# Cross-attention on eight cores: the weight product moved ahead of the projections, the audio statistics moved into the text projection, and two parameter rows copied to PSUM

## The chip, the cores and the metric

The kernel runs on all 8 cores of one Trainium2 chip. Each core computes two of the 16 batches with the same program and its own copy of the weights; the cores exchange nothing. The metric is the device time of the slowest core in microseconds (us).

## The reference, cut to what matters

```python
text_p  = x @ W_text + b_text             # x: (16, 512, 512)
audio_p = ctx @ W_audio + b_audio         # ctx: (16, 512, 384)
Q = layer_norm(text_p, g1, beta1)
K = layer_norm(audio_p, g2, beta2)
alpha = softmax(Q @ K.T / sqrt(512))
H = (alpha @ audio_p) @ W_out + b_out
out = layer_norm(H + x, g_out, beta_out)
```

Everything is float32. layer_norm takes mean and variance over the last axis (512) with an epsilon of 1e-5.

## The kernel before, in words

Every product is made of three TensorE passes: each operand is cut into a rounded part (`_hi`) and a rest (`_lo`), and hi·hi, hi·lo and lo·hi are added up in PSUM. ScalarE makes most `_hi` parts, VectorE most `_lo` parts, GpSimd some of them. There are eight PSUM banks of 128x512: `S[0..3]` and `R[0..3]`.

The mean over the hidden axis is taken out of the weights and the biases ahead of the products (`w_mean`, `b_mean`), so a projection leaves centred rows and a layer norm needs only the sum of squares. `W_audio @ W_out` is multiplied once into `wv` (the "weight product": 36 matmuls), so that the last product is (probabilities @ context) @ wv. A row `res_row` = `b_out + b_audio @ W_out` is added to the residual x; the sum `res_parts` that it needs is made on VectorE from `wo_in` (`res_part`, L825 to L831).

The work of one side (text or audio) and one batch is: project, add the bias (`add_bias`), square (`square`), add the four chunks of squares to one (`add_square`), sum over partitions on TensorE (`sum_squares`, L295), variance on ScalarE, power of -0.5 on GpSimd (`inverse_deviation`, L935), transpose it back on TensorE (`spread`, L303), scale (`norm`, L695), then `normed_hi` (L469) and `normed_lo` (L702). `scores(b, t)` starts on chunk k when `normed_lo` of chunk k of both sides is made. Then come the row maximum (`score_max`), the exponential, the transposes of the probabilities (`transpose_probs`, L330), `probs_ctx`, `output` and the last layer norm.

The order of the work is written out by hand, one list for each engine, tied by semaphores. Every engine goes through its list in order. On TensorE before: text projection of batch 0, audio projection of batch 0, weight product (with the statistics of the text side inside it), text projection of batch 1, scores of batch 0, audio projection of batch 1, transposes, `probs_ctx`, outputs, scores of batch 1, and so on. Eleven small matmuls on a tile of ones (`WARM_UP`, L352) run ahead of the data. GpSimd adds `res_row` to the residual of batch 0 and then to that of batch 1 (`add_residual`, L947, four instructions each), and cuts the rests `c_lo` of the context rows (L940).

SyncE issues all loads in order: text weights and x columns, audio weights and context columns, then `w_audio_t` and `w_out`; then loads which wait until their buffer is free. For batch 1 the last tile of rows is done in two halves. The final rows are scaled by `go_row` (by GpSimd in `scale1`, L971, by VectorE for the last tile in `scale_last`, L767) and finished by `finish1` (L772) with `be_row`; both rows lie in SBUF.

## Time and profile before

| | us |
|---|---|
| median of 2 runs (134.45 to 135.1) | 134.77 |
| the profiled execution | 134.88 |
| its span (first to last instruction) on the slowest core, core 0 | 132.4 |
| spans of the other cores | 128.6 to 132.2 |
| TensorE busy on core 0 | 119.0 (90%) |
| VectorE, ScalarE, GpSimd busy | 92.0, 79.8, 57.3 |

The time of an execution is about 2.5 us more than the span of its slowest core: what lies around the program is in the one and not in the other. TensorE is busy nine tenths of the span, the other engines less; each figure is an average over stages with different limits.

### The profile page before, as it was taken

The page shows a single profiled execution, that of the slowest core. Times are in us where ns is not written, and L with a number is a line of the kernel's source. Part 1 is how long each engine was busy: PE and PEld are TensorE (multiplying, and loading weights), DVE is VectorE, ACT ScalarE, POOL GpSimd, SP SyncE. Part 2 cuts the span into 40 slices and gives each one's busy share as a digit, 9 for nine tenths or more (in the row PEclk, how much of TensorE's full clock was granted, in tenths as well). Part 3 has the DMA queues.
Part 4 walks back from the last instruction along what each step waited for, and adds up shares of the span by engine and source line. Part 5 has one row for each costly group of instructions (what it writes and reads, how often), then busy time and mean ns, then how long its engine had stood idle before and what let it go on. Part 6 is the DMA issues. An engine that isn't in the chain of part 4 may idle for free.

```text
span 132.4 us, 1653 instructions; the slowest of 8 cores (128.6 to 132.4 us)
## 1 busy us (share of the span) xinstructions
PE 119.0 (90%) x559; PEld 98.3 (74%) x559; DVE 92.0 (69%) x155; ACT 79.8 (60%) x160; POOL 57.3 (43%) x56
## 2 busy tenths in 40 slices
PE   6549999999999999989999999999999999999500
PEld 7437788888888787768889888888888888888400
DVE  0268859999999989994756742699944593225970
ACT  4046525998789799935249962491082964675700
POOL 2000000120778130399970333969459202966920
PEclk9965899999999999999999999999999999999965
DMA  2699999409988270000420000000002200031245
GB/s 93 105 345 318 311 325 326 161 0 268 288 207 266 49 282 0 0 0 0 139 98 0 5 0 0 0 0 2 0 5 79 79 0 0 0 115 43 79 105 133
DMA packets 5911, 14.00 MB, mean 106 GB/s; under 512 B 784, under 2 KB 1552, under 8 KB 5520
## 3 DMA queue, kind: packets, MB, share of 16 engines
q1 hardware_dynamic: 5760, 13.78, 34.1%
q10 hardware_dynamic: 144, 0.13, 0.4%
q8 instruction: 4, 0.07, 0.2%
q14 instruction: 3, 0.02, 0.1%
HBM read 11.81 MB, written 2.10 MB: 105 GB/s over the span
## 4 chain that ended last, share of the span: by engine, by line
PE 69%; DVE 15%; DMA 5%; issue 4%; ACT 3%; DVEq 1%; SPq 0%
PE bank L240 46%; PE bank L262 17%; DMA xT_in<-in_x_cols 5%; PE bank L330 3%; DVE kT_lo L702 2%; PE bank L295 2%; DVE cT_lo L652 2%; DVE qT_lo L702 2%; DVE q_raw L695 2%; DVE wv_lo L783 1%; ACT wv_hi L584 1%; DVE xT_in L772 1%; DVE q_squares L689 1%; DVE res_parts L829 1%; PE bank L303 1%
## 5 line engine op out<-in xcount | busy, mean ns | idle before, releaser
L930 POOL TENSOR_TENSOR q_squares<-q_squares 128x512 f32<-128x512 f32 x3 | 3.9, 1299 | 31.6 <-ACT q_squares L460 31.6
L479 ACT ACTIVATE probs<-bank,s_bias 128x512 f32<-128x512 f32 x8 | 5.5, 687 | 17.0 <-DVE s_bias L710 17.0
L240 PE MATMUL bank<-pT_hi,c_hi 128*128 128x512 f32 x36 | 14.5, 401 | 0.0
L240 PE MATMUL bank<-pT_hi,c_lo 128*128 128x512 f32 x36 | 14.1, 391 | 0.0
L240 PE MATMUL bank<-pT_lo,c_hi 128*128 128x512 f32 x36 | 14.0, 390 | 0.0
L240 PE MATMUL bank<-kT_hi,qT_hi 128*128 128x512 f32 x32 | 12.7, 396 | 0.0
L240 PE MATMUL bank<-kT_lo,qT_hi 128*128 128x512 f32 x32 | 12.5, 391 | 0.0
L240 PE MATMUL bank<-kT_hi,qT_lo 128*128 128x512 f32 x32 | 12.5, 390 | 0.0
L940 POOL TENSOR_TENSOR c_lo<-c_in,c_hi 128x384 fp32r<-128x384 f32 x8 | 10.0, 1282 | 1.3 <-ACT c_hi L443 1.3
L708 DVE TENSOR_REDUCE s_max<-bank 128x1 f32<-128x512 f32 x8 | 5.5, 686 | 5.9 <-PE bank L240 5.9
L930 POOL TENSOR_TENSOR k_squares<-k_squares 128x512 f32<-128x512 f32 x3 | 3.9, 1288 | 13.0 <-ACT k_squares L460 13.0
L702 DVE SCALAR_TENSOR_TENSOR kT_lo<-k_raw,cols,kT_hi 128x512 fp32r<-128x512 f32 x8 | 8.5, 1084 | 0.6 <-ACT kT_hi L469 0.6
L262 PE MATMUL bank<-xT_hi,wt_hi 128*128 128x512 f32 x16 | 5.5, 471 | 3.4 <-ACT wt_hi L450 3.4
L652 DVE TENSOR_TENSOR cT_lo<-bank,cT_hi 128x512 fp32r<-128x512 f32 x6 | 4.1, 688 | 6.3 <-ACT cT_hi L443 6.3
L443 ACT ACTIVATE xT_hi<-xT_in 128x512 fp32r<-128x512 f32 x8 | 4.7, 620 | 6.2 <-DMA xT_in<-in_x_cols 6.2
L240 PE MATMUL bank<-wv_hi,cT_hi 128*128 128x512 f32 x21 | 8.4, 398 | 0.0
L240 PE MATMUL bank<-wv_hi,cT_lo 128*128 128x512 f32 x21 | 8.3, 394 | 0.0
L240 PE MATMUL bank<-wv_lo,cT_hi 128*128 128x512 f32 x21 | 8.3, 394 | 0.0
L240 PEld LDWEIGHTS bank<-pT_hi,c_lo 128*128 128x128 f32 x36 | 6.8, 188 | 1.5
L240 PEld LDWEIGHTS bank<-pT_lo,c_hi 128*128 128x128 f32 x36 | 6.8, 188 | 1.3
L443 ACT ACTIVATE cT_hi<-bank 128x512 fp32r<-128x512 f32 x6 | 3.6, 595 | 7.0 <-PE bank L240 7.0
L240 PEld LDWEIGHTS bank<-pT_hi,c_hi 128*128 128x128 f32 x36 | 6.8, 188 | 1.3
(146 smaller groups left out, 347.2 us busy)
## 6 DMA issues: line engine op xcount, KB each, us to landing
c_in<-in_ctx_rows SPq DMA_DIRECT2D x2, 768.0 KB, 7.3
q_raw<-in_w_text SPq DMA_DIRECT2D x4, 256.0 KB, 7.0
xT_in<-in_x_cols SPq DMA_DIRECT2D x4, 256.0 KB, 7.2
probs<-in_w_out SPq DMA_DIRECT2D x4, 256.0 KB, 9.1
xT_in<-in_x_cols SPq DMA_DIRECT2D x1, 1024.0 KB, 10.0
y<-in_x_rows SPq DMA_DIRECT2D x1, 1024.0 KB, 10.2
xT_in<-in_x_rows SPq DMA_DIRECT2D x1, 1024.0 KB, 5.9
out_rows<-y SPq DMA_DIRECT2D x4, 256.0 KB, 2.7
```

Of the source, the lines that this page charges most:

```text
L240: last = nc.tensor.matmul(psum, l, r, start=(k == 0 and n == 0), stop=(k == chunks - 1 and n == 2))
L262: last = nc.tensor.matmul(side.banks[0][c][:, :], l, r, start=(k == 0 and n == 0), stop=(k == side.chunks - 1 and n == 2))
L295: last = nc.tensor.matmul(side.stat[:, t:t + 1], side.squares[:, 0, t * P:(t + 1) * P], ones[:, 0:1], start=True, stop=True)
L330: last = nc.tensor.transpose(S[j][:, t * P:(t + 1) * P], probs[:, t, j * P:(j + 1) * P], ident[:, :])
L443: nc.scalar.activation(hi, whole, ACT.Copy).then_inc(made, 1)
L479: nc.scalar.activation(probs[:, t, :], S[t][:, :], ACT.Exp, scale=SCALE, bias=s_bias[:, t:t + 1], accum_out=p_sum[:, t:t + 1]).then_inc(s_ ...
L652: nc.vector.tensor_tensor(lo, whole, f(hi), ALU.subtract).then_inc(made, 1)
L695: nc.vector.scalar_tensor_tensor(out=side.raw[:, c, :], in0=side.raw[:, c, :], scalar=cols[:, side.g, c:c + 1], in1=side.stat[:, :], op0=A ...
L702: nc.vector.scalar_tensor_tensor(out=side.lo[:, c, :], in0=side.raw[:, c, :], scalar=cols[:, side.beta, c:c + 1], in1=f(side.hi[:, c, :]), ...
L708: nc.vector.reduce_max(s_max[:, t:t + 1], S[t][:, :], AX.X).then_inc(s_smax, 1)
L930: nc.gpsimd.tensor_tensor(side.squares[:, 0, :], side.squares[:, 0, :], side.squares[:, c, :], ALU.add).then_inc(side.added, 1)
L940: nc.gpsimd.tensor_tensor(lo, whole, f(hi), ALU.subtract).then_inc(made, 1)
```

## The change: what it does

- Order of the loads and of the start: `w_audio_t` and `w_out` are loaded first, then the audio side with `cols`, then the text side, then the three parameter rows. TensorE does the weight product first, by passes over the three banks in place of bank by bank, then the audio projection, then the text projection of batch 0, then that of batch 1. The warm-up is 9 matmuls in place of 11.
- Sum of squares and spread of the audio side of batch 0 are inside the text projection (before its chunks 2 and 3); those of the text side are inside the text projection of batch 1; those of the text side of batch 1 are after the first and second chunk of the audio projection. In batch 1 the audio side's spread comes after half of `probs_ctx(0, 2)` where it came before all of it.
- ScalarE takes the row means of the audio weights and of `wv` with the accumulated sum of a copy; VectorE keeps those of the text weights.
- All sums of squares' chunks are added on VectorE; before, GpSimd did 6 of 12. VectorE also does the bias of some more chunks.
- `w_out` lands in `y0`, which holds the rows of batch 0 later: their load now waits for `res_part`, and `res_part` moves to after `score_max(0, 3)`. `res_row` is made during `probs_ctx(0, 1)`.
- The x columns of batch 1 come in four loads in place of one.
- ScalarE copies `go_row` and `be_row` to `S[0]` and `S[1]` near the end; `finish1` and `scale_last` read them there. The last outputs are made tile by tile, and `finish1` of tile 0 and of tile 1 comes earlier in VectorE's list.

```diff
-    WARM_UP = 11
+    WARM_UP = 9
...
-        wo_in, waT_in = probs, c_in
+        wo_in, waT_in = y0, c_in
...
+        go_psum, be_psum = S[0], S[1]
...
+            for k in range(KH):
+                sp.dma_start(waT_in[:, k, :], w_audio_t[k * P:(k + 1) * P, :]).then_inc(s_waT_in[k], DMA)
+                sp.dma_start(wo_in[:, k, :], w_out[k * P:(k + 1) * P, :]).then_inc(s_wo_in[k], DMA)
...
+            sp.wait_ge(s_resparts, KH)
             sp.dma_start(y0[:, :, :], x_rows[0, :, :].rearrange("p (t h) -> p t h", t=T)).then_inc(s_x_in[0], DMA)
...
+            def wv_product():
+
+                for k in range(KH):
+                    for n in range(3):
+                        if n == 0:
+                            pe.wait_ge(s_waThi, k + 1)
+                            pe.wait_ge(s_wohi, k + 1)
+                        elif n == 1:
+                            pe.wait_ge(s_wolo, k + 1)
+                        else:
+                            pe.wait_ge(s_waTlo, k + 1)
+                        for i in range(KD):
+                            l, r = tile(i, waT_hi, waT_lo, wo_hi, wo_lo)(k)[n]
+                            last = nc.tensor.matmul(S[i][:, :], l, r, start=(k == 0 and n == 0),
+                                                    stop=(k == KH - 1 and n == 2))
+                            if k == KH - 1 and n == 2:
+                                last.then_inc(s_wvmm, 1)
...
+            def residual_row():
+
+                pe.wait_ge(s_ones_r, 1)
+                pe.wait_ge(s_resphi, 1)
+                pe.wait_ge(audio.biased, 2 * KH)
+                nc.tensor.matmul(R[3][:, :], ones_r[:, :], res_parts_hi, start=True, stop=False)
+                pe.wait_ge(s_resplo, 1)
+                nc.tensor.matmul(R[3][:, :], ones_r[:, :], res_parts_lo, start=False, stop=True).then_inc(s_resmm, 1)
...
+            wv_product()
+            project_as_cut(audio, s_cThi, s_cTlo, s_wahi, s_walo,
+                           between=lambda k, n: (k, n) == (1, 1) and sum_biases())
...
+            def wv_bank_evicted(c):
+                if c < KD:
+                    pe.wait_ge(s_wvlo, c + 1)
+                else:
+                    pe.wait_ge(s_bmean, 1)
+
+            def audio_statistics(k, n):
+                if (k, n) == (2, 0):
+                    sum_squares(audio, 0)
+                elif (k, n) == (3, 0):
+                    pe.wait_ge(s_ident, 1)
+                    spread(audio, 0)
+
+            project_as_cut(text, s_xThi, s_xTlo, s_wthi, s_wtlo, wv_bank_evicted, audio_statistics)
+            pe.wait_ge(audio.biased, 1)
+            project1(text, 0, s_xTlo1, lo_last=True)
+            pe.wait_ge(audio.biased, 2)
+            project1(text, 1, s_xTlo1)
+            sum_squares(text, 0)
+            pe.wait_ge(audio.biased, 3)
+            project1(text, 2, s_xTlo1, ks=range(2))
             spread(text, 0)
+            project1(text, 2, s_xTlo1, ks=range(2, KH))
+            pe.wait_ge(audio.normed, KH)
+            project1(text, 3, s_xTlo1)
+            for t in range(T):
+                scores(0, t)
...
             probs_ctx(0, 0)
-            probs_ctx(0, 1, (0,))
+            probs_ctx(0, 1, (0, 1))
             pe.wait_ge(s_plo, T)
             sum_squares(audio, 1)
-            probs_ctx(0, 1, (1, 2, 3))
-            spread(audio, 1)
-            probs_ctx(0, 2)
+            residual_row()
+            probs_ctx(0, 1, (2, 3))
+            probs_ctx(0, 2, (0, 1))
+            spread(audio, 1)
+            probs_ctx(0, 2, (2, 3))
...
-            first_outputs(1)
-            output(1, 2)
+            for t in range(T - 1):
+                output(1, t)
...
+            def first_audio_hi(c):
+
+                act.wait_ge(s_wa[c], DMA)
+                nc.scalar.activation(wa_hi[:, c, :], wa_in[:, c, :], ACT.Copy, scale=-1.0 / H,
+                                     accum_out=w_mean[:, c:c + 1]).then_inc(s_wamean, 1)
+                act.wait_ge(s_cT0[c], DMA)
+                cut(cT_hi[:, c, :], cT_in[:, c, :], s_cThi)
+                act.wait_ge(s_wamean, c + 1)
+                nc.scalar.activation(wa_hi[:, c, :], wa_in[:, c, :], ACT.Identity,
+                                     bias=w_mean[:, c:c + 1]).then_inc(s_wahi, 1)
...
+            def rows_to_psum():
+
+                act.wait_ge(s_rows, 3 * DMA)
+                for i, row in enumerate((go_row, be_row)):
+                    act.wait_ge(s_pclo, done(1, KD, i))
+                    nc.scalar.activation(S[i][:, :], row[:, :], ACT.Copy).then_inc(s_rows_psum, 1)
...
             probs_ctx_lo(0, 0)
+            dve.wait_ge(s_rows, 3 * DMA)
+            dve.wait_ge(s_resmm, 1)
+            nc.vector.tensor_tensor(res_row[:, :], R[3][:, :], res_row[:, :], ALU.add).then_inc(s_res, 1)
+            probs_ctx_lo(0, 1)
             norm(audio, 1, 0)
-            probs_ctx_lo(0, 1)
-            for c in range(1, KH):
-                norm(audio, 1, c)
-            normed_lo(audio, 1, 0)
+            norm(audio, 1, 1)
             probs_ctx_lo(0, 2)
-            normed_lo(audio, 1, 1)
-            normed_lo(audio, 1, 2)
-            normed_lo(audio, 1, 3)
+            norm(audio, 1, 2)
+            norm(audio, 1, 3)
+            for c in range(KH):
+                normed_lo(audio, 1, c)
...
+            dve.wait_ge(s_rows_psum, 2)
+            finish1_whole(0)
             output_rows(1, 2)
-            finish1_whole(0)
+            finish1_whole(1)
             output_rows_last(0, LEFT, R[3])
             scale_last(0, LEFT)
             output_rows_last(1, RIGHT, S[3])
             scale_last(1, RIGHT)
-            finish1_whole(1)
             finish1_whole(2)
...
-            inverse_deviation(text, 1)
+            inverse_deviation(audio, 1)
             add_residual(0)
-            add_square(audio, 1, 1)
-            add_square(audio, 1, 2)
-            inverse_deviation(audio, 1)
             add_residual(1)
+            rstd0(0)
             for t in range(T):
                 rest(c_lo[:, t, :], c_in[:, t, :], c_hi[:, t, :], s_chi, done(1, T, t), s_clo)
-            rstd0(0)
```

## Rows read from the trace of the kernel before

**Rows 1.** The cores: span and mean granted clock of TensorE.

```profile
core 0: 132.4 us, clock 0.953
...
core 6: 132.2 us, clock 0.969
core 7: 128.6 us, clock 0.989
```

**Rows 2.** Timeline of TensorE on core 0, the start: start us, duration us, operation.

```profile
0.99 4.12 PE L352 MATMUL bank<-ones 128*128 128x128 f32 x22 [0.99 <-POOL ones L917]
8.55 2.04 PE L262 MATMUL bank<-xT_hi,wt_hi 128*128 128x512 f32 x4 [3.44 <-ACT wt_hi L450]
...
13.81 1.27 PE L262 MATMUL bank<-xT_hi,wt_hi 128*128 128x512 f32 x4
```

**Rows 3.** Core 0's chain that ended last, its first pieces: start, us, what.

```profile
1.18 5.96 DMA xT_in<-in_x_cols
...
7.16 0.63 ACT xT_hi L443
7.79 0.62 ACT wt_hi L450
```

**Rows 4.** Cores 7 and 6: TensorE's timeline, and core 6 by windows.

```profile
7.92 1.17 PE L262 MATMUL bank<-xT_hi,wt_hi 128*128 128x512 f32 x4 [1.87 <-ACT wt_hi L450]
...
27.31 1.17 PE L262 MATMUL bank<-cT_lo,wa_hi 128*128 128x512 f32 x4 [2.01 <-DVE wa_lo L666]
...
29.00:30.00 1.00, 1.00 (x4) 0.71 (x4) 1.00 (x2) 0.96 (x2) 0.00 (x0) 0.50 1.16 317
```

**Rows 5.** VectorE's groups by form: count, busy us, mean ns, idle before.

```profile
L783 DVE SCALAR_TENSOR_TENSOR wv_lo<-bank,wv_mean,wv_hi 128x512 fp32r<-128x512 f32 x3 | 2.2, 746 | 0.0
L829 DVE SCALAR_TENSOR_TENSOR res_parts<-probs,cols,res_parts 128x512 f32<-128x512 f32 x3 | 2.2, 743 | 0.0
```

**Rows 6.** Timeline of TensorE on core 0, 58 to 60 us.

```profile
58.80 0.39 PE L240 MATMUL bank<-kT_hi,qT_lo 128*128 128x512 f32 x1
59.89 1.02 PE L295 MATMUL bank<-ones,q_squares 128*128 128x1 f32 x8 [0.71 <-DVE q_squares L689]
```

**Rows 7.** Timeline of TensorE on core 0, 80 to 93 us.

```profile
80.23 0.95 PE L295 MATMUL bank<-ones,k_squares 128*128 128x1 f32 x8
...
83.22 0.60 PE L303 MATMUL bank<-ident,audio_rstd 128*128 128x128 f32 x4
...
90.62 0.39 PE L240 MATMUL bank<-kT_hi,qT_hi 128*128 128x512 f32 x1
...
92.69 0.39 PE L240 MATMUL bank<-kT_hi,qT_hi 128*128 128x512 f32 x1
```

**Rows 8.** Timeline of GpSimd and VectorE on core 0, 81 to 92 us.

```profile
81.55 1.02 POOL L935 TENSOR_TENSOR audio_rstd<-audio_var_eps,consts 128x4 f32<-128x4 f32 x1 [3.13 <-ACT audio_var_eps L464]
82.54 5.04 POOL L947 TENSOR_TENSOR xT_in<-xT_in,res_row 128x512 f32<-128x512 f32 x4
...
85.12 2.06 DVE L695 SCALAR_TENSOR_TENSOR k_raw<-k_raw,cols,bank 128x512 f32<-128x512 f32 x3
...
88.65 0.73 DVE L702 SCALAR_TENSOR_TENSOR kT_lo<-k_raw,cols,kT_hi 128x512 fp32r<-128x512 f32 x1
...
90.74 1.50 DVE L702 SCALAR_TENSOR_TENSOR kT_lo<-k_raw,cols,kT_hi 128x512 fp32r<-128x512 f32 x1
```

**Rows 9.** Timeline of core 0 at the end, 115 to 129 us.

```profile
115.65 0.39 PE L240 MATMUL bank<-wv_hi,cT_hi 128*128 128x512 f32 x1
...
124.80 1.26 POOL L971 TENSOR_TENSOR probs<-xT_in,go_row 128x512 f32<-128x512 f32 x1
...
125.17 1.17 DVE L767 TENSOR_TENSOR probs<-xT_in,go_row 128x256 f32<-128x256 f32 x1
...
126.09 0.66 POOL L966 TENSOR_TENSOR y_rstd<-y_var,consts 128x1 f32<-128x1 f32 x1
126.26 2.19 DVE L772 SCALAR_TENSOR_TENSOR xT_in<-probs,y_rstd,be_row 128x512 f32<-128x512 f32 x4
```

458 lines of the change are left out of this document (216 added, 242 removed).

## The prediction, made before the changed kernel ran

> **What bounds the kernel now.** I read the cores first. Core 0 is the slowest with 132.4 us, core 6 has 132.2 and core 7 only 128.6 [rows 1]. The program is the same on all, so some 4 us are decided by when data lands and by what TensorE's clock does, not by the amount of work.
>
> Then I read TensorE's timeline. From 8.55 us to the tail it has matmuls back to back, and it is the bound: nine 128x512 matmuls take 92.69 - 90.62 = 2.07 us, so one counts 0.23 us (the 0.39 us of a row overlaps its neighbours) [rows 7]. The change adds and removes no large matmul, so it can win or lose in four places only: the start, holes between matmuls, the clock, and the tail.
>
> The start: the warm-up ends at 5.11 and the first real matmul starts at 8.55 [rows 2]. The chain of waits says why: the x columns land at 7.14 (1.18 + 5.96), then ScalarE cuts them (0.63) and makes the weight part (0.62) [rows 3]. After this gap of 3.44 us the first 12 matmuls take 13.81 - 8.55 = 5.26 us where 12 x 0.23 = 2.76 would do: the clock is at 1.2 GHz, its lower level, and 2.5 us are lost [rows 2]. Core 7 starts after a gap of 1.87 us and does its first four in 1.17 us, at 2.4 GHz [rows 4]. But an early start isn't all: core 6 later waits 2.01 us for a rest of the audio weights (`wa_lo`), which is behind the text biases in VectorE's list, and after it the granted clock is 0.50 for a stretch [rows 4].
>
> The holes after that: on core 0 one of 59.89 - 59.03 = 0.86 us, where the chunks of squares of the text side of batch 1 are added too late, by GpSimd in turn with VectorE [rows 6].
>
> The tail: from the end of `probs_ctx` at 115.65 to VectorE's last instruction at 126.26 + 2.19 = 128.45 are 12.8 us [rows 9]; the last store takes the rest to 132.4.
>
> **The change part by part.** *Start.* The first pair to land is now `w_audio_t` chunk 0 (192 KB) and `w_out` chunk 0 (256 KB) in place of 256 + 256 KB. The chain behind the second landing has one ScalarE instruction less, as both parts are plain cuts and the first can be made before the second lands: 0.62 less [rows 3]. How much earlier the second pair lands isn't in the trace: between nothing (what stalls the second transfer stays) and about 3 us (it follows its predecessor by its own length). I take 0.5, near the first end, for the second load stays second in the queue. TensorE then starts at 8.55 - 1.1 = 7.45. The warm-up now ends at 0.99 + 4.12 x 9/11 = 4.36, a gap of 3.1 us, nearer to core 0's 3.44 than to core 7's 1.87 [rows 2, 4]; so I count the same slow stretch as before and no gain from it. Start: **-1.1** (-0.6 to -3.6, and 2.5 more if the clock stays up).
>
> *First third.* The audio projection now needs its data 36 matmuls (8.3 us) after the start, and the text projection 36 more after that. Means of the audio weights move to ScalarE (a copy with a sum, one more instruction for each of three chunks), which at this time has slack: TensorE needs 2.76 us for a chunk, ScalarE under 2.1 (three instructions of about 0.63 [rows 3]). The hole that core 6 has disappears, as no biases stand in front of the audio rests any more. `wv` must leave `S[0..2]` before the text projection may start; two passes of three ScalarE instructions and three VectorE ones, 6 x 0.63 + 0.7 = 4.5 us, against 8.3 us of audio projection. No cost. The statistics of the audio side (bias, squares, six VectorE instructions of 0.66) have 24 matmuls of cover and need about 5 of 5.5 us. No cost, but little slack (0 to 0.3). Six additions of squares move from GpSimd to VectorE, which is not late where they now stand.
>
> *Text side of batch 0.* Between its sum of squares and its spread are 6 matmuls, 1.4 us plus the switch. Variance on ScalarE (0.3) and the power (1.02 in [rows 8], 1.5 at most) need 1.4 to 1.9. A wait of **+0.4** (0 to 0.6). After it VectorE needs 8 x 0.66 = 5.3 us until `normed_lo` is complete, TensorE has 27 matmuls (6.2 us) until its last chunk is needed: no wait.
>
> *Text side of batch 1.* All three additions are now on VectorE, and 9 matmuls of the audio projection stand ahead of the sum of squares, with scores behind them. I count VectorE's list up from the first score: it is done about 1.5 us before TensorE gets there. The hole is gone: **-0.9**. On core 0 a further quarter of a microsecond of waiting for `xT_lo` in the middle of the text projection of batch 1 goes too: **-0.2**. `res_part` (4 instructions, 2.5 us) now stands ahead of `norm(text, 1)` and the rows of batch 0 wait for it in SyncE's queue, with the rows of batch 1 behind them. Both loads have 12 us until GpSimd takes them; the cover is the audio projection, the transposes and `probs_ctx`. Nothing.
>
> *Audio side of batch 1: a new stall.* Call R the end of the spread. Before: R = 83.6, the first score of batch 1 at 90.62, its fourth chunk at 92.69 [rows 7], so VectorE has 9.1 us from R to `normed_lo` of chunk 3. After: only 6 matmuls of `probs_ctx` and 18 of `output` are left behind the spread, 24 x 0.23 = 5.7 us, and the fourth chunk comes at R + 7.75. VectorE: two norms (0.68 each [rows 8]), a wait for `probs_ctx(0, 2)` and its `hi` until R + 2.2, its `lo` 0.65, two norms: R + 4.2. Then four `normed_lo`. One takes 0.73 alone, but 1.50 where GpSimd works beside it [rows 8]: with both vector inputs in SBUF it starts when GpSimd's instruction has ended. A norm with one input in PSUM takes 0.68 beside `add_residual`: not held up. And GpSimd is busy throughout: `res_row` is now ready only 1.4 us after the sum of squares, and then come both `add_residual`, 8 x 1.26 = 10.1 us [rows 8], until about R + 7.8 with nothing in the way. The two engines take turns: one GpSimd instruction (1.27) and the part of the VectorE one that holds the port (0.43) are 1.7 us a turn. So `normed_lo` of chunks 0 to 3 is made at about R + 5.8, 7.5, 9.2 and 9.9; TensorE asks for them at 5.7, 6.4, 7.1, 7.75. It ends 2.1 us late: **+2.1**. Bounds: 0.4, if GpSimd were out of step or done (four at 0.67 from R + 4.9 to 7.6 and a late first one), and 2.9, if the first meets a full instruction and all four take a turn. I take 2.1 by the rows' turn.
>
> The Trainium skill (*SBUF — State Buffer*, "Who interferes with whom") says that a VectorE instruction with two SBUF inputs and a GpSimd one that reads SBUF exclude each other for the whole instruction, whoever comes first. By a mere sharing of the port the four would overlap and the stall be near the lower bound; by that rule it is the turn above, and the trace agrees (1.50 for 0.73).
>
> *Tail.* One after another, tile 0 is complete after 9 matmuls in place of 15, so VectorE starts about 1.2 us earlier; the last chunk of `pcT_lo` has 6 matmuls of cover in place of 12: +0.1 (0 to 0.3). The right half's `scale_last` takes 1.17 because GpSimd's L971 runs from 124.80 to 126.06 [rows 9]; with `go_psum` it has one SBUF input and takes about 0.4. `finish1` of tile 1 moves off the last stretch. The new path: last product 8.6 us after 115.65, half a row 0.5, square, sum and variance on ScalarE 0.9, power 0.66, two half finishes 0.85: about 11.8 in place of 12.8, with steps of 0.05 between. The copies to PSUM are two ScalarE instructions of 0.6 where ScalarE idles. Tail: **-1.0** (-0.4 to -1.4).
>
> Instructions with a PSUM operand take 746 ns, those with SBUF alone 743 [rows 5], so the operand itself costs nothing by the rows. The Trainium skill's cost table for VectorE (*VectorE: DVE Perf Modes*, "The TRN2 errata — SBUF-src ops pay a fixed extra latency per instruction") gives PSUM sources 62 cycles more at 0.96 GHz. By it the seven instructions would cost an estimated 0.45 us and the tail be worth half as much. Those rows speak against it.
>
> **Sum.** -1.1 + 0.4 - 0.9 - 0.2 + 2.1 + 0.1 - 1.0 = -0.6. The profiled execution took 134.88 with its span of 132.4; the median is 134.77, 0.1 less. 134.77 - 0.6 = 134.2; as every unsure term of the start can only help, I put it at **134.0**.
>
> **The rivals.** *Early start.* The second pair lands right behind the first: TensorE starts near 5, the clock stays up (-2.5) and -3.5 in place of -1.1. What comes back is waiting for the audio data, 1 to 2 us, since all transfers still have to pass. For it: core 7 shows a short gap with full clock [rows 4], and no small load (`cols`) is third in the queue any more. Against it: the load that is late is the second one, issued before `cols` [rows 3]. Time: 134.0 - 2.4 - 2.5 + 1.7 = 130.8.
>
> *No stall in batch 1.* GpSimd is through earlier or VectorE goes first. Then -2.1: 131.9. Against it are the four `normed_lo` of before, which do meet GpSimd [rows 8].
>
> *Slower: the stall pulls the clock down.* If the waits in the first score of batch 1 come to some 2 us without matmuls between, TensorE may fall to 1.2 GHz as core 6 did after its wait of 2.01 us: half speed from about 28.6 to 31.7, 1.5 us lost [rows 4]. With the stall at its upper bound (+0.8): 134.0 + 0.8 + 1.5 = 136.3. Against it: the waits of my count come in three pieces with 0.7 us of matmuls between, none longer than 1.1. It decides once a single piece grows to what core 6 had.
>
> *The change doesn't do what it says:* if the landing is no earlier and PSUM operands don't help, 0.5 + 0.6 come back: 135.1, inside the range.
>
> **How the numbers follow.** Forecast (133 to 135.2): 0.50. Early start: 0.20. No stall: 0.12. Clock falls: 0.12. Early start and no stall, 128.7: 0.04. Something else, to the slow side: 0.02. The likeliest gives 134.0. For 8 in 10 the range takes in the early start's 130.8 and most of the slower case: 130.4 to 136.1. A change of 2% (2.7 us) is about what a measurement of this kernel can tell from none: under 132.07 lie the early start, the two smaller cases and part of the third: 0.30; over 137.5: 0.05; between: 0.65.
>
> **What would show it.** TensorE's first matmul with `wo_hi` at 7.4 on the slow cores; granted clock 0.50 behind it; no wait at the sum of squares of the text side of batch 1; in the first score of batch 1 three waits for `kT_lo`, 2.1 us in all, with `kT_lo` at 1.2 us and more beside L947; in the tail half rows with `go_psum` at 0.4 and 11.8 us from the first output matmul of batch 1 to VectorE's end. The prediction is wrong if the start is before 6 on all cores, or if that score has no hole.

## The result

The changed kernel takes 1.038 times the kernel before, 95% interval 1.031 to 1.045: slower, by about 5 us. The prediction said 134.0 us, in a range of 130.4 to 136.1. The profiled execution of the changed kernel took 139.75 us, with a span of 137.3. (In many of its runs one die had a lower granted clock, which makes the median over all runs 147.8; they are left out of every comparison here.) A second measurement beside later experiments gave 1.037 (1.025 to 1.050).

**The profile after.** The cores first: the loss is not the same on all. Cores 1, 2, 5 and 6 take 131.2 to 133.3 us, which is about what cores took before [rows 1]; 0, 3, 4 and 7 take 134.7 to 137.3.

```profile
core 0: 137.0 us, clock 0.966
core 1: 131.9 us, clock 0.992
...
core 4: 137.3 us, clock 0.966
core 5: 131.8 us, clock 0.986
core 6: 131.2 us, clock 0.994
core 7: 134.7 us, clock 0.972
```

TensorE's timeline on core 4, the slowest, at the start. It answers to [rows 2].

```profile
5.06 0.95 PE L324 MATMUL bank<-pT_hi,c_hi 128*128 128x512 f32 x3
...
8.11 0.93 PE L324 MATMUL bank<-pT_hi,c_hi 128*128 128x512 f32 x3 [0.71 <-ACT pT_hi L458]
```

The first real matmul is at 5.06 in place of 8.55 and at full clock; on all eight cores it is between 4.86 and 5.82. So the start gave 3.5 us, three times what was predicted. The same engine from 23 to 35 us, the text projection:

```profile
23.41 0.87 PE L264 MATMUL bank<-xT_hi,wt_hi 128*128 128x512 f32 x3
28.31 0.49 PE L264 MATMUL bank<-xT_hi,wt_hi 128*128 128x512 f32 x1 [4.03 <-DVE b_mean L872]
30.05 2.05 PE L264 MATMUL bank<-xT_lo,wt_hi 128*128 128x512 f32 x4 [1.25 <-DVE wt_lo L710]
31.89 1.91 PE L264 MATMUL bank<-xT_hi,wt_lo 128*128 128x512 f32 x4
33.60 1.91 PE L264 MATMUL bank<-xT_hi,wt_hi 128*128 128x512 f32 x4
35.30 1.33 PE L264 MATMUL bank<-xT_lo,wt_hi 128*128 128x512 f32 x4
```

The fourth bank, `S[3]`, isn't free until `b_mean` is read from it: 4.03 us of waiting, 1.25 more for `wt_lo`, and after that groups of four matmuls start 1.7 to 1.8 us apart in place of 0.93: the clock is at 1.2 GHz, its lower level, and 12 matmuls take 35.30 - 30.05 = 5.25 us where 12 x 0.23 = 2.8 would do. Why is `b_mean`, one instruction of 0.15 us, late? VectorE's timeline on core 4:

```profile
23.60 0.67 DVE L702 TENSOR_REDUCE w_mean<-q_raw 128x1 f32<-128x512 f32 x1
24.31 0.15 DVE L704 TENSOR_SCALAR w_mean<-w_mean 128x1 f32<-128x1 f32 x1
27.31 0.69 DVE L702 TENSOR_REDUCE w_mean<-q_raw 128x1 f32<-128x512 f32 x1 [2.85 <-DMA q_raw<-in_w_text]
28.03 0.15 DVE L704 TENSOR_SCALAR w_mean<-w_mean 128x1 f32<-128x1 f32 x1
28.10 0.15 DVE L872 TENSOR_SCALAR b_mean<-bank 128x2 f32<-128x2 f32 x1
28.29 0.36 DVE L716 TENSOR_SCALAR bias_cols<-cols,b_mean 128x4 f32<-128x4 f32 x2
28.55 0.68 DVE L696 TENSOR_TENSOR xT_lo<-xT_in,xT_hi 128x512 fp32r<-128x512 f32 x1
```

It stands behind the mean of text weight chunk 3, and that chunk lands at 27.3 us, 14.7 after its issue at 12.54. The rests of chunk 0, which landed long before, stand behind it too. On cores 1, 2, 5 and 6 the chunk lands at 22.5 to 23.4 and TensorE doesn't wait for `b_mean`; on 0, 3, 4 and 7 at 26.1 to 27.3, and it waits 3.5, 3.0, 4.0 and 2.1 us.

The first score of batch 1 on core 4, TensorE, VectorE and GpSimd (it answers to [rows 7, 8]):

```profile
94.47 0.40 PE L240 MATMUL bank<-wv_hi,cT_lo 128*128 128x512 f32 x1
95.24 0.47 PE L240 MATMUL bank<-kT_hi,qT_hi 128*128 128x512 f32 x1 [0.36 <-issue]
...
96.89 0.50 PE L240 MATMUL bank<-kT_hi,qT_hi 128*128 128x512 f32 x1 [0.72 <-DVE kT_lo L758]
...
98.58 0.49 PE L240 MATMUL bank<-kT_hi,qT_hi 128*128 128x512 f32 x1 [0.73 <-DVE kT_lo L758]
...
93.26 5.92 DVE L758 SCALAR_TENSOR_TENSOR kT_lo<-k_raw,cols,kT_hi 128x512 fp32r<-128x512 f32 x4
...
87.02 5.05 POOL L1005 TENSOR_TENSOR y<-y,res_row 128x512 f32<-128x512 f32 x4
92.03 5.95 POOL L1005 TENSOR_TENSOR xT_in<-xT_in,res_row 128x512 f32<-128x512 f32 x4
```

This is the predicted stall: three pieces, counted from starts (0.23 us of steady spacing taken off) 0.54 + 0.89 + 0.89 = 2.3 us, on every core. Four `kT_lo` take 5.92 us beside GpSimd's additions, which stretch too (5.95 for 5.05). The first three `kT_lo` take 1.87, 1.77 and 1.77 us each, the fourth, when GpSimd is through, 0.74; the third starts 1.69 us after the second, the predicted turn of 1.7. The clock does not fall here.

The tail of core 4, VectorE, then the stores of the last rows (queue, count, size, median us from issue to landing); it answers to [rows 9].

```profile
131.72 0.48 DVE L818 SCALAR_TENSOR_TENSOR xT_in<-bank,p_inv,xT_in 128x256 f32<-128x256 f32 x1 [0.21 <-issue]
132.24 0.42 DVE L823 TENSOR_TENSOR probs<-xT_in,bank 128x256 f32<-128x256 f32 x1
...
133.81 0.87 DVE L828 SCALAR_TENSOR_TENSOR xT_in<-probs,y_rstd,bank 128x256 f32<-128x256 f32 x2 [0.48 <-POOL y_rstd L1021]
```

```profile
out_rows<-xT_in SPq DMA_DIRECT2D x1, 128.0 KB, 2.0
out_rows<-xT_in ACTq DMA_DIRECT2D x1, 128.0 KB, 2.2
```

The right half's scaling takes 0.42 us for 1.17, as predicted. The last stores land after 2.0 and 2.2 us; in the kernel before it was 3.5 and 3.6.

**Where the time went**, slowest core before (0) to slowest core after (4), by three marks on TensorE:

| stretch | before | after | difference |
|---|---|---|---|
| to the first real matmul | 8.55 | 5.06 | -3.5 |
| to the first score of batch 0 | 44.93 | 52.76 | +7.8 |
| to the first output product of batch 1 | 62.17 | 64.55 | +2.4 |
| to the end of the span | 16.75 | 14.93 | -1.8 |

The sum is +4.9 = 137.3 - 132.4. A wait costs a little more than the idle time in brackets. Counted from starts, as the stall above is, the two waits above are 4.2 + 1.5 = 5.7 of the 7.8, and four small ones 2.1 (`pT_hi` 0.9; `q_squares`, `text_rstd` and `b_sums` 0.4 each). The slow stretch of 2.5 us was there before too [rows 2]: it moved from the start to the text projection. What is left nearly cancels: matmuls a little further apart (0.233 us for 0.229 in the projections) against the two matmuls of `res_row`, which moved to the next stretch. That stretch has the stall of 2.3 and these two, 0.5, and no longer the hole of 0.9 [rows 6]. The last one has 0.5 from VectorE and 1.3 from the stores.

### The profile page after: what moved, and what is told of

Same layout as the page of the kernel before. It is cut to its first block, busy times and chain, and to the rows that moved or that the text cites. A ratio compares the mean times of both kernels' runs of the same rounds, so it can differ in the third digit from the quotient of the medians.

```text
span 137.3 us, 1656 instructions; the slowest of 8 cores (131.2 to 137.3 us)
## 1 busy us (share of the span) xinstructions
PE 121.7 (89%) x555; PEld 97.9 (71%) x555; DVE 93.9 (68%) x160; ACT 79.9 (58%) x162; POOL 47.1 (34%) x50
## 4 chain that ended last, share of the span: by engine, by line
PE 60%; DMA 11%; DVE 10%; SPq 8%; issue 3%; ACT 3%; POOL 2%; POOLq 0%; DVEq 0%
PE bank L240 43%; DMA q_raw<-in_w_text 11%; PE bank L264 10%; DVE kT_lo L758 3%; PE bank L299 3%; SPq L195 3%; PE bank L344 3%; SPq L196 2%; DVE k_raw L751 2%; PE bank L307 1%; SPq L191 1%; SPq L190 1%; DVE q_raw L727 1%; DVE q_squares L745 1%; POOL text_rstd L993 1%
## 5 line engine op out<-in xcount | busy, mean ns | idle before, releaser
L240 PE MATMUL bank<-kT_hi,qT_hi 128*128 128x512 f32 x32 | 12.8, 399 | 1.8 <-DVE kT_lo L758 1.4
L993 POOL TENSOR_TENSOR text_rstd<-text_var_eps,consts 128x4 f32<-128x4 f32 x2 | 2.7, 1330 | 27.2 <-ACT text_var_eps L491 27.2
L240 PE MATMUL bank<-pT_hi,c_hi 128*128 128x512 f32 x24 | 9.5, 394 | 0.0
L240 PE MATMUL bank<-pT_lo,c_hi 128*128 128x512 f32 x24 | 9.4, 391 | 0.0
L240 PE MATMUL bank<-pT_hi,c_lo 128*128 128x512 f32 x24 | 9.3, 390 | 0.0
L240 PEld LDWEIGHTS bank<-kT_hi,qT_hi 128*128 128x128 f32 x32 | 6.0, 188 | 4.5 <-DVE kT_lo L758 2.3
L751 DVE SCALAR_TENSOR_TENSOR k_raw<-k_raw,cols,bank 128x512 f32<-128x512 f32 x8 | 5.5, 743 | 3.9 <-PE bank L307 3.9
L496 ACT ACTIVATE qT_hi<-q_raw,cols 128x512 fp32r<-128x512 f32 x8 | 5.5, 717 | 4.3 <-DVE q_raw L751 4.3
L998 POOL TENSOR_TENSOR c_lo<-c_in,c_hi 128x384 fp32r<-128x384 f32 x8 | 7.9, 1020 | 0.0
L496 ACT ACTIVATE kT_hi<-k_raw,cols 128x512 fp32r<-128x512 f32 x8 | 5.5, 719 | 3.3 <-DVE k_raw L751 3.3
L264 PEld LDWEIGHTS bank<-xT_hi,wt_hi 128*128 128x128 f32 x16 | 3.4, 225 | 5.2 <-DVE b_mean L872 4.4
```

Of the source, the lines that this page charges most:

```text
L240: last = nc.tensor.matmul(psum, l, r, start=(k == 0 and n == 0), stop=(k == chunks - 1 and n == 2))
L264: last = nc.tensor.matmul(side.banks[0][c][:, :], l, r, start=(k == 0 and n == 0), stop=(k == side.chunks - 1 and n == 2))
L496: nc.scalar.activation(side.hi[:, c, :], side.raw[:, c, :], ACT.Identity, bias=cols[:, side.beta, c:c + 1]).then_inc(side.hi_made, 1)
L751: nc.vector.scalar_tensor_tensor(out=side.raw[:, c, :], in0=side.raw[:, c, :], scalar=cols[:, side.g, c:c + 1], in1=side.stats[b][:, :], o ...
L993: nc.gpsimd.tensor_tensor(side.rstd[:, :], side.var[:, :], consts[:, MINUS_HALF, :], ALU.pow).then_inc(side.rstd_made, 1)
L998: nc.gpsimd.tensor_tensor(lo, whole, f(hi), ALU.subtract).then_inc(made, 1)
```

## The experiments

Where several runs follow, each ratio is to the kernel before run beside it, as that took 134.9 to 136.1 us on different occasions. The occasions differ in TensorE's clock. In the profiles of `means_a`, `means_b`, `rows_late`, `gpsimd_order`, `tail_sbuf`, `before_swap`, `before_best` and `order_best` the granted clock is 0.81 on every core for 6.5 to 18 us, beginning between 13 and 23 us, whatever the kernel; the kernel before beside them took 135.9 to 136.1. No other profile here has such a stretch, and the kernel before took 134.9 to 135.1 beside them. A kernel that waits in this stretch anyway loses less by it, so ratios from different occasions compare only to about 1 us (136.0 - 135.0).

This is `rows_late`, core 6, from 20 to 28 us (window; busy time and instructions of TensorE, its weight loads, VectorE, ScalarE and GpSimd; granted clock, DMA share, GB/s):

```profile
20.00:28.00 8.00, 5.96 (x22) 4.38 (x21) 6.77 (x16) 4.18 (x8) 0.00 (x0) 0.81 0.38 145
```

**What holds the text projection up: VectorE's list or the landing?** `means_a` moves the means of the biases ahead of two means of text weights, `means_b` puts each mean just ahead of where it is needed.

```diff
 means_a
-            text_mean(2); text_mean(3)
             b_mean, centre_biases()
+            text_mean(2); text_mean(3)
 means_b
             text_mean(0)
+            b_mean, centre_biases()
             text_mean(1); wv_rest(0..2); first_text_lo(0); add_bias0(audio, 1..3)
+            text_mean(2)
             first_text_lo(1); add_square(audio, 0, 1..3)
+            text_mean(3)
             first_text_lo(2); first_text_lo(3)
```

> Edit: on VectorE the bias means and the centring of the biases stand ahead of the means of text weight chunks 2 and 3; nothing else moves. In the changed kernel TensorE waits 4.03 us on core 4 for b_mean in the fourth bank of the text projection, and then 1.25 us for wt_lo. Theory A (VectorE's whole list is held by the landing of text chunk 3 at 27.3 us, so everything behind it is late, not b_mean alone): the wait for b_mean goes, and the same time is waited at the next pass for xT_lo or wt_lo of chunk 0, which is still behind the means: first matmul of the second pass at 29 to 30 us on cores 0, 3 and 4 as before, the granted clock falls the same, 139 to 140.5 us, same as the changed kernel. Theory B (b_mean is the bottleneck): the hole goes and the clock stays up, 3 to 6 us less, 134 to 136.5.

> Edit: on VectorE the bias means are computed behind the mean of text chunk 0, and the means of text chunks 2 and 3 each stand just ahead of the chunk's rests, so that nothing of chunks 0 and 1, nor the audio biases, waits for the landing of chunks 2 and 3. Theory A (order of VectorE's list against a late landing): no wait for b_mean, second pass of the text projection at 24.5 to 25.5 us on all cores, no stretch at 0.50 clock from 28 to 35 us, slowest core down by 4 to 6 us: 134 to 135.5. Theory B (the transfers themselves are too late, whatever the order): TensorE waits as long, only later, at chunk 2 or 3: 138 to 140. The three waits in the first score of batch 1 (2.1 us) stay under both.

`means_a`: ratio 1.022 (1.012 to 1.031). No core waits for `b_mean` any more, but core 1, where chunk 3 landed at 26.7, shows what takes its place:

```profile
24.60 1.09 PE L264 MATMUL bank<-xT_hi,wt_hi 128*128 128x512 f32 x4
28.97 2.05 PE L264 MATMUL bank<-xT_lo,wt_hi 128*128 128x512 f32 x4 [3.28 <-DVE wt_lo L710]
30.81 1.91 PE L264 MATMUL bank<-xT_hi,wt_lo 128*128 128x512 f32 x4
```

All four banks go, and then the wait is at the next pass, with the clock down behind it: theory A. Theory A expected the changed kernel's time, though, and the ratio is lower. Part of this is the edit: here the second pass starts 2.3 us after the landing (28.97 - 26.7), in the changed kernel 2.75 (30.05 - 27.3). The chunk landed 0.6 us earlier in this run, and its clock was lower from 16 to 23 us; what each of these gave isn't shown. `means_b`: 1.018 (1.011 to 1.025). The wait for `b_mean` and the stretch at half clock behind it are gone, but only about half of the expected gain came. TensorE's waits on its slowest core, 5:

```profile
PE bank L282 <- ACT xT_hi L458: 2.0, 1, 2.0
PE bank L240 <- DVE kT_lo L758: 1.4, 2, 0.7
PE bank L324 <- ACT pT_hi L458: 1.3, 2, 0.9
```

So the order of the list was one fault, as theory A has it, and a part of theory B holds too: the projection of batch 1 then meets its own columns too early (`xT_hi`, 2.0). Core 5 also has 15 us at 0.81, where matmuls start 0.262 us apart for 0.229: by an estimate 15 x (1 - 0.229 / 0.262) = 1.9 us. So the shortfall may have two causes; no run parts them.

**Why do the text weights land late?** In `rows_late` the three broadcast rows are loaded where the kernel before loads them.

```diff
-            three broadcast rows           # right behind the text loads
             xT_in (batch 1), c_in, cT_in (batch 1)
+            three broadcast rows
```

> Edit: the three loads of rows broadcast to 128 partitions are issued behind the columns of batch 1, as in the kernel before, in place of right behind the text loads. In the changed kernel the cores move 165 to 215 GB/s from 14 to 20 us where the kernel before moves 304 to 326. Theory C (the broadcast loads, or their traffic on neighbouring cores, slow the text loads): rate back to 300 GB/s, text chunk 3 landed by 23 to 24 us on all cores in place of 26 to 27 on four of them, hole of 4 us down to under 1, 134.5 to 136.5. Theory D (the text loads are late because eight loads stand ahead of them and the rate dips whatever follows): chunk 3 lands at 26 to 27 us on the slow cores as now, 139 to 140.

1.013 (1.007 to 1.019), for 1.038. The times are 137.1 us and 139.7, and the lower clock will not have made the first shorter: this small edit gives back about 2.6 us or more, half of the loss. Chunk 3 has landed by 23.9 us on all cores, where it was 27.3 at the latest; on the slow cores it lands 1.3 us after chunk 2, in the changed kernel 3.2 to 4.8. Two cores still wait for `b_mean`; this is the longer wait, on core 6:

```profile
25.51 0.55 PE L264 MATMUL bank<-xT_hi,wt_hi 128*128 128x512 f32 x1 [0.86 <-DVE b_mean L872]
```

So the three rows that the change loads early are one cause of the late landing. They aren't the only one: three cores still move 189 to 191 GB/s from 14 to 20 us, and on them chunk 2 lands at 22.3 to 22.6, as late as before the edit. Which cores are slow is the clue. This is one pair of cores in the changed kernel (columns as above), first core 4, then core 5:

```profile
14.00:20.00 6.00, 5.78 (x27) 4.44 (x26) 4.30 (x10) 6.00 (x16) 0.00 (x0) 1.00 0.95 202
...
14.00:20.00 6.00, 5.93 (x27) 4.59 (x26) 5.17 (x13) 6.00 (x17) 0.00 (x0) 1.00 0.99 314
```

The pairs 0 and 1, 2 and 3, 4 and 5, 6 and 7 have 186 and 302, 324 and 203, 202 and 314, 309 and 198. In the eight traces of kernels with the changed order, 27 of 32 such pairs have exactly one core under 245 GB/s, now one and now the other. (The 165 to 215 GB/s that the expectation gives the changed kernel hold for four of its cores.) In the kernel before all cores have 279 to 321 in this window; there the x columns are loaded earlier, and from 8 to 14 us three of its four pairs are split: 236 and 356, 231 and 360, 217 and 362 (the pair 0 and 1 has 341 and 378). This is its pair 4 and 5:

```profile
8.00:14.00 6.00, 4.86 (x21) 3.38 (x20) 3.73 (x10) 2.49 (x4) 0.00 (x0) 1.00 0.96 231
...
8.00:14.00 6.00, 5.36 (x17) 4.38 (x18) 5.55 (x13) 3.61 (x6) 0.00 (x0) 0.72 1.04 360
```

**What makes a load slow?** The kernel before gave two cheaper tests: its second load of all, the x columns, is reached at 4.8 to 7.9 us, the second load of the changed kernel at 4.1 to 5.0. `before_cols` moves the small load behind the text loads, `before_swap` issues the x columns first.

```diff
 before_cols
-                    if side_first and c == 1:
-                        sp.dma_start(cols ...)
+                if side_first:
+                    sp.dma_start(cols ...)       # behind the loop over c
 before_swap
+                    if first: sp.dma_start(inp ...)
                     sp.dma_start(w ...)
+                    if not first: sp.dma_start(inp ...)
```

> Edit, to the kernel before: the load of the small columns is issued behind the four text pairs in place of third. It tests why the second load of the kernel before lands at 4.8 to 7.2 us and that of the changed kernel at 4.1 to 4.7. Theory E (the many small packets of the third load hold the second one up): the x columns of chunk 0 land by 4.5 on all cores, TensorE starts at 5.5 to 6 in place of 6.3 to 8.6, clock stays up, 131 to 133.5 us. Theory F (it is the source or size of the load, x columns in 8 KB rows against w_out in 2 KB rows): landing unchanged, same time.

> Edit, to the kernel before: of the very first pair of loads the x columns are issued first and the text weights second. The small load's place has been ruled out (before_cols). Theory F (a load of x columns lands later than one of weights, wherever it stands): x columns land at 5 us or later though issued first, the weights at 4 to 5. Theory G (whatever stands second lands late in the kernel before): x columns land at 3.4 to 4.1 as the weights did, and the weights at 5 to 7.

`before_cols`: 1.005 (1.001 to 1.008), x columns at 6.0 to 8.9 us; theory E falls. `before_swap`, a single run (137.9 us, where the kernel before took 136.1): issued first, the x columns are reached at 5.4 to 7.7 us on all cores, and the weights behind them at 6.1 to 9.0. Core 0, ScalarE and VectorE:

```profile
7.72 0.63 ACT L447 ACTIVATE xT_hi<-xT_in 128x512 fp32r<-128x512 f32 x1 [5.39 <-DMA xT_in<-in_x_cols]
...
8.64 0.69 DVE L661 TENSOR_REDUCE w_mean<-q_raw 128x1 f32<-128x512 f32 x1 [8.64 <-DMA q_raw<-in_w_text]
```

It is the load itself, as theory F has it. But the weights behind it are late too, where theory F had them at 4 to 5: the slow load holds up what is behind it. What differs is how it lies in memory: 128 pieces of 2 KB, each 8 KB from the next, where a chunk of weights is one piece of 256 KB. (The context columns lie in 2 KB pieces too, 6 KB apart. While they pass in the changed kernel, from 8 to 14 us, all cores have 288 to 316 GB/s.) The last experiments lay the columns out chunk by chunk; the computation is the same.

```diff
-                    sp.dma_start(inp[:, c, :], src[0, :, c * L:(c + 1) * L])
+                    sp.dma_start(inp[:, c, :], src[0, c * P:(c + 1) * P, :])
...
-        return a.reshape(n, P, r // P, d // P, P).transpose(0, 4, 3, 2, 1).reshape(n, P, (d // P) * r)
+        return a.reshape(n, P, r // P, d // P, P).transpose(0, 3, 4, 2, 1).reshape(n, d, r)
```

> Edit, to the changed kernel: x and context columns lie chunk by chunk in memory (a chunk is one piece of 256 KB, as of the weights) in place of 2 KB pieces 8 KB (6 KB) apart; the computation is the same. Theory H (the spread-out pieces are what is slow): the rate stays at 290 GB/s or more from 7 to 20 us on all cores, text weight chunk 3 lands by 23 to 24 us everywhere, the wait for b_mean is under 1 us, ratio to the kernel before 1.005 to 1.02. Theory I (eight cores reading at once are the limit, whatever the layout): some cores at 200 GB/s as before, chunk 3 at 26 to 27 us on them, ratio 1.03 to 1.04.

> Edit, to the kernel before: only the layout of the columns. From best_contig over before_best (0.9583 to 0.9765) the layout is worth 1.9% there; expected 0.978 to 0.984 of the kernel before, 132.0 to 132.8 us if that takes 134.9. TensorE starts at 5.6 to 6.5 on all cores, no stretch at the lower clock. If so the change costs 2% on the new layout too (changed_contig 1.001): the stall of 2.1 us and the waits of VectorE's order, less the tail. If it is above 0.99 the layout mostly helps the changed order.

`changed_contig`: 1.001 (0.998 to 1.005) for 1.038. The same pair of cores, 4 and then 5:

```profile
14.00:20.00 6.00, 5.82 (x27) 4.46 (x26) 4.59 (x10) 5.68 (x16) 0.00 (x0) 1.00 0.96 283
...
14.00:20.00 6.00, 6.00 (x29) 4.78 (x28) 5.16 (x12) 6.00 (x17) 0.00 (x0) 1.00 0.98 298
```

All cores have 283 to 320 GB/s, the last text chunk is reached by 22.1 to 23.7 us, and only core 0 waits for `b_mean` (0.9). That is theory H, and with no edit to any engine's list. The three rows are still loaded early here, so the long waits need both: the spread-out x columns and the rows behind them; taking either away leaves at most 0.9 us of waiting for `b_mean`. The edit moves the context columns too, so no run shows whether the 2 KB pieces or the 8 KB between them are what is slow. `before_contig`: 0.978 (0.971 to 0.985). So the kernel before pays 2% for the layout and the changed one 3.6%; on the good layout the change costs 1.001 / 0.978, still 2.3%.

**The stall.** `gpsimd_order` lets GpSimd idle while VectorE makes the four `kT_lo`.

```diff
             add_residual(0)
-            add_residual(1)
             rstd0(0)
+            add_residual(1)
```

> Edit: on GpSimd the power for rows 0 and 1 of batch 0 stands between the additions of the residual to batch 0 and those to batch 1, so that GpSimd idles while VectorE makes the rests of the audio side of batch 1. Theory of the prediction (the two engines take turns at SBUF): the three waits of the first score of batch 1, 2.1 us in all, go to under 0.4, the four kT_lo take 0.75 us each in place of 1.7, and the time falls by 1.5 to 2.1 us: 137.6 to 138.3. Rival (VectorE's list is simply too long there): kT_lo falls, but the waits stay over 1 us; under 1 us gained.

Core 0, VectorE and GpSimd:

```profile
91.94 2.73 DVE L758 SCALAR_TENSOR_TENSOR kT_lo<-k_raw,cols,kT_hi 128x512 fp32r<-128x512 f32 x4
...
85.74 5.04 POOL L1005 TENSOR_TENSOR y<-y,res_row 128x512 f32<-128x512 f32 x4
```

2.73 us for 5.92, and TensorE waits for nothing from 84 to 125 us: the theory of the prediction holds, the rival doesn't. The ratio, 1.006 (1.001 to 1.012), fell by more than the stall is worth: the longest wait for `b_mean` is 2.6 us in this run, and its occasion had the lower clock. The clean figure is from the first score of batch 0 to the first output product of batch 1, at full clock in both: 64.56 us in `changed_contig` and 61.90 in `three_contig`, within 0.1 on all cores: 2.7 us less. The Trainium skill (*SBUF — State Buffer*, "Who interferes with whom") has such a pair of instructions exclude each other. The trace agrees: beside GpSimd's additions one `kT_lo` follows another after 1.7 us, and with nothing but these additions moved after 0.66.

**The tail.** `before_tail` is the kernel before with only the tail of the change. `tail_sbuf` takes the PSUM operands out of that again.

```diff
 tail_sbuf, against before_tail
-   ... go_psum[:, half] ...  in1=be_psum[:, columns]
+   ... go_row[:, half] ...   in1=be_row[:, columns]
```

> Edit, to the kernel before: only the tail of the change, output gamma and beta copied into PSUM by ScalarE, the output products of batch 1 tile by tile, and the finishing of rows 0 and 1 moved ahead. Expected by the prediction: the right half's scaling takes 0.42 us in place of 1.17, from the end of the weighted context to VectorE's end 11.8 us in place of 12.8, 1.0 us less (0.4 to 1.4), so 133.4 to 134.4 if the kernel before takes 134.8. Rival: the extra hole before the last chunk of pcT_lo and the two copies eat it, under 0.3.

> Edit: before_tail with the last rows' gamma and beta read from SBUF again; the copies into PSUM, the tile order and the finishing order of the tail stay. It parts the tail's gain of 1.9 us. If the PSUM operands make it (VectorE no longer held by GpSimd's scaling of tile 2), the right half's scaling goes from 0.42 back to about 1.2 us and 0.5 to 0.8 us of the 0.80 that VectorE ends earlier are lost, ratio 0.990 to 0.993. If the order of products and the earlier stores make it, under 0.3 us is lost, ratio 0.986 to 0.988.

`before_tail`: 0.986 (0.978 to 0.995), 1.9 us. From the end of the last `pcT_lo` to VectorE's end it takes 10.48 us in place of 11.28, on all cores: 0.8. The other 1.1 are behind VectorE: on the slowest core the last stores land after 2.0 and 2.1 us for 3.5 and 3.6, and from VectorE's end to the span's end seven cores of the kernel before take 3.4 to 4.0 us, seven of `before_tail` 2.4 to 2.7. The likely reason is that the store of tile 1 no longer goes out with them (`tail_sbuf`, which keeps this order, has 2.1 and 2.2 on its slowest core). `tail_sbuf`: 0.995 (0.992 to 0.998), and the stretch takes 11.9. `before_tail` and then `tail_sbuf`, VectorE, and GpSimd of `tail_sbuf`, all on core 4:

```profile
124.57 0.74 DVE L784 SCALAR_TENSOR_TENSOR xT_in<-probs,y_rstd,bank 128x512 f32<-128x512 f32 x1
```

```profile
123.28 0.75 DVE L784 SCALAR_TENSOR_TENSOR xT_in<-probs,y_rstd,be_row 128x512 f32<-128x512 f32 x1
...
125.80 1.70 DVE L784 SCALAR_TENSOR_TENSOR xT_in<-probs,y_rstd,be_row 128x512 f32<-128x512 f32 x1 [0.35 <-POOL y_rstd L979]
...
123.44 1.75 POOL L984 TENSOR_TENSOR probs<-xT_in,go_row 128x512 f32<-128x512 f32 x1 [0.29 <-DVE xT_in L744]
...
125.67 1.28 POOL L984 TENSOR_TENSOR probs<-xT_in,go_row 128x512 f32<-128x512 f32 x1
```

The PSUM operands are worth 11.9 - 10.5 = 1.4 us, more than the 0.5 to 0.8 expected; the new order without them would be 0.6 worse than the old one in this stretch. It isn't the half row that is caught (0.42 both times) but the finishing of whole tiles, and in each of two meetings the engine that starts second is the one that is long. VectorE's finishing of tile 0 starts at 123.28 and takes 0.75; GpSimd's scaling starts at 123.44 and takes 1.75 for 1.29, which makes `y_rstd` late. Then GpSimd's next scaling starts at 125.67 and takes 1.28, and VectorE's finishing starts at 125.80 and takes 1.70 for 0.74. Alone, such an instruction takes 0.74 with either operand.

**Together.** `all_three` is `means_b`, `rows_late` and `gpsimd_order` in one. `order_best` adds the first two text rests ahead of the audio biases, and statistics a pass or a chunk later. `before_best` is `before_tail` with the sum of squares of the text side of batch 1 later, to take the hole of [rows 6]:

```diff
             scores(0, 0); scores(0, 1)
-            sum_squares(text, 1)
             scores(0, 2)
-            spread(text, 1)
+            sum_squares(text, 1)
             scores(0, 3)
             project1(audio, 0), chunk 0
+            spread(text, 1)
             project1(audio, 0), chunks 1 and 2
```

> Edit: the three edits together, means of text weights each just ahead of its own chunk's rests, broadcast rows loaded late, and the residual additions of batch 1 behind the first power on GpSimd. Theory (text weights land late, VectorE's list holds everything behind them; and two engines take turns in the first score of batch 1): gpsimd_order took 1.6% off alone, rows_late and means_b 2 to 2.5% each, overlapping; together no core waits for b_mean or kT_lo, spans of 129 to 131.5, 0.98 to 1.00 of the kernel before, so 132.5 to 135.5 us. Rival (the landing of the last text chunks or of the columns of batch 1 stays the bound): waits at wt_lo and xT_hi of 1 to 3 us remain on the cores whose transfers run at 200 GB/s, and the ratio is 1.005 to 1.015.

> Edit: the three edits together, and in addition both first text rests ahead of the audio biases on VectorE, text chunk 2 ahead of three squares on ScalarE, audio statistics two passes later in the text projection, text statistics of batch 0 one chunk later in batch 1's. It takes away the wait of 1.2 us for wt_lo that all eight cores of all_three have at text chunk 1, and the 0.3 to 0.7 for q_squares. Theory (VectorE's order is what is left of the loss in the first third): 1.2 to 1.9 us under all_three, 0.976 to 0.981 of the kernel before, 131.5 to 132.2. Rival (an earlier TensorE only meets the next transfer: columns of batch 1, text chunk 2): the waits come back at xT_hi or wt_hi, 0.985 to 0.990.

> Edit: the kernel before with the tail of the change, and in it the sum of squares of the text side of batch 1 three columns of scores in (behind the third in place of the second) and its spread inside the first audio projection of batch 1, with the third and fourth row maxima ahead of the norms on VectorE. The hole of 0.86 us that all eight cores of the kernel before have in front of this sum should be gone. Theory (the hole is on the path and nothing else is late): 0.7 to 0.9 us under the tail alone, 0.979 to 0.981 of the kernel before, 131.8 to 132.1 us. Rival (the norms are now late for the fourth audio projection, or the fourth row maximum delays the transposes): nothing gained, 0.986.

> Edit, to all_three: the same layout. Theory H: rate above 290 GB/s on all cores to 20 us, columns of batch 1 in time, the waits for pT_hi (up to 1.2) and xT_hi (up to 1.0) shrink, 0.5 to 1.5 us under all_three: 0.979 to 0.986. Theory I: 0.988 to 0.992 as all_three.

> Edit, to order_best: the layout of the columns. three_contig took 0.9786 and has 1.2 us of waits for wt_lo and 0.3 to 0.7 for q_squares on every core, which order_best doesn't have. Theory (with the data in time VectorE's order is all that is left): 0.965 to 0.970. Rival (the waits come back elsewhere, at k_squares and xT_hi, as on half the cores of order_best): 0.973 to 0.979. To beat best_contig (0.9583) it would need 2.7 us under three_contig, which neither expects.

> Edit, to before_best: the same layout. Theory H: x columns of chunk 0 land at 4.2 to 5.2 us (as w_out did in the changed kernel) in place of 4.4 to 8.9, TensorE starts at 5.6 to 6.5 on all cores with the clock up, 1 to 2.5 us under before_best: 0.960 to 0.970 of the kernel before. Theory I: landing as before, 0.975 to 0.980.

| | old layout | chunk by chunk |
|---|---|---|
| before | 1 | 0.978 (0.971 to 0.985) |
| changed | 1.038 (1.031 to 1.045) | 1.001 (0.998 to 1.005) |
| all three repairs | 0.990 (0.985 to 0.994) | 0.979 (0.973 to 0.984) |
| `order_best` | 0.987 (0.981 to 0.994) | 0.986 (0.978 to 0.994) |
| `before_tail` | 0.986 (0.978 to 0.995) | |
| `before_best` | 0.977 (0.972 to 0.981) | 0.958 (0.954 to 0.963) |

`best_contig`, 129.05 us where the kernel before takes 134.9, beats both kernels. Its x columns are reached at 4.2 to 4.9 us, and TensorE's waits after the warm-up on its slowest core, 1, are these:

```profile
PE bank L264 <- ACT wt_hi L456: 1.0, 1, 1.0
PE bank L264 <- DVE wa_lo L682: 0.9, 1, 0.9
```

In `before_best` the wait at the sum of squares is gone, and the ratio falls by 0.010 from `before_tail` (1.3 us, 0.7 to 0.9 expected; the intervals allow it). `all_three` and `three_contig` lie in the ranges of their theories; `before_best`, `best_contig` and `changed_contig` came out a little faster than theirs. `order_best` and `order_contig` are misses: the waits they remove come back at `k_squares` (0.5 to 1.0), `xT_hi` (0.4 to 1.4) and `qT_lo` (0.3), as the rival said both times. Its range held for `order_best` alone: `order_contig` is at 0.986, outside 0.973 to 0.979 too. By the ratios the layout gives this order nothing, by the times 1.9 us (134.7 and 132.8); the first was taken on an occasion with the lower clock.

## Why the prediction was wrong, step by step

- **First third, "No cost": the step that failed, and the one that decided.** It asked if `wv` leaves its banks and if the audio statistics are covered (both are: no core waits for `wv_lo` or the audio sums) and not when the text weights land, nor what is queued behind them on VectorE. The means of chunks 2 and 3 stand there ahead of `b_mean` and of the rests of chunk 0. Price: 5.3 us of idle time on core 4, 5.7 counted from starts. `means_a` shows that the whole list is held, `means_b` that its order matters, `rows_late` and `changed_contig` that the landing was late by two things together: the three rows that the change loads early, which the prediction put at nothing without a word, and the layout of the x columns, which both kernels share.
- **Start, -1.1:** mis-sized, it is -3.5. I gave both ends and took the one near nothing, since "the second load stays second in the queue". `before_swap` shows that the place in the queue wasn't the reason. My stated mark for being wrong, a start before 6 on all cores, is what happened; it was the rival of the early start, whose 1 to 2 us of "waiting for the audio data" were in truth about 1 us there and over 5 later. The gap of 3.1 us after the warm-up did not come either. I had the warm-up end at 4.36 by its number of matmuls; it ended at 5.2, as its 18 instructions start 0.21 us apart to the end, while the last eight of the 22 before start 0.11 us apart. On core 4 the first real matmul follows it at once.
- **The clock:** the rival had TensorE fall to its lower level after a long wait, in the score of batch 1. It did fall, but after the waits of 4.0 and 1.25 us in the text projection, and on cores 0, 3 and 7 too; it did not after the three short pieces of the stall.
- **Stall in the first score of batch 1, +2.1:** right in place, in its three pieces and in its mechanism; 2.3.
- **Text side of batch 0, +0.4:** right, 0.4 at the spread counted from starts; but another 0.4 at the sum of squares that I hadn't counted.
- **Hole of batch 1, -0.9:** right, it is gone on all cores.
- **Tail, -1.0:** the total is -1.8, but not by the path that I summed. That path, VectorE's, gave half: 12.3 us from the first output product to VectorE's end in place of 12.8, where I had 11.8 (in `before_tail` it is 12.0). The stores' 1.1 to 1.3 were not a term of the sum. That PSUM operands cost nothing extra held: 0.74 us either way. The Trainium skill's table (*VectorE: DVE Perf Modes*, "The TRN2 errata — SBUF-src ops pay a fixed extra latency per instruction") would have them cost more; the measurement decides.

Even with all data in time the first third isn't free: from the first real matmul to the first score of batch 0 `changed_contig` takes 45.4 to 47.9 us and `before_contig` 43.4 to 44.9. Waits for `wt_lo` (1.2 to 1.7 on the eight cores; the rests stand in VectorE's list behind late means or behind the audio biases) and the small ones above make most of it, and `order_contig` shows that taking them out one by one brings others. What a better order of the three products would be stays open.

## What to carry to other kernels

When the order of loads changes, write down for each load when it lands at the rate that the trace shows and which instruction of which in-order list waits for it first; then ask what else stands behind that instruction. A reduction of late data in the middle of such a list holds all that follows, however small it is. When a load lands late, compare how its source lies in memory before its place in the queue is changed.

## What the runs showed of the hardware

- While loads of 2 KB pieces 8 KB apart are in flight, one core of a pair can fall to 182 to 243 GB/s with 302 or more on the other (257 in one pair of 27); with the same bytes in one piece all cores of `changed_contig` have 283 to 320. While pieces 6 KB apart pass, no core falls (288 to 316). The Trainium skill (*HBM Reference*, "Specifications (TRN2)") says that the two cores of a domain share its bandwidth. That in no pair both cores are under 245 fits this; but a pair of the changed kernel, each with one slow core, moves 488 to 527 GB/s together and a pair of `changed_contig` 581 to 634, so a shared limit alone doesn't explain it. No run here shows why the layout matters.
- The place in the queue is not what made the x columns late: issued first, they came at 5.4 to 7.7 us, a chunk of weights issued first at 3.3 to 4.1, and the x columns issued second but in one piece at 4.2 to 5.1.
- Loads issued later can delay an earlier one: with the three broadcast rows behind it the last text chunk of the changed kernel lands 2.7 to 4.8 us after the one before it, in `rows_late` 1.2 to 2.5. With the columns in one piece (`changed_contig`) it is 1.2 to 2.0 though the rows are behind it.
- Of a VectorE instruction with two SBUF inputs and a GpSimd one that reads SBUF, the one that starts second is long: 1.75 for 1.29 us on GpSimd, 1.70 for 0.74 on VectorE, the first at its usual length both times.
- The record of the granted clock has 1.00, 0.50 and also 0.81, the last for up to 18 us on all cores in the eight profiles named above and in no other. Full matmuls start 0.262 us apart there for 0.229 (four in 23.70 - 22.65 = 1.05 us in `rows_late`, core 6). No run here shows what brings it on.
